# Turning the gates' and head rows' input straight from its table, with the weights loaded in the layer norms and 16 slot scatters placed elsewhere

## The chip, the core and the metric

One core of a Trainium2 chip runs the whole program. A core has TensorE (matrix products, in the rows PE, its weight loads PEld), VectorE (DVE), ScalarE (ACT), GpSimd (POOL) and SyncE (SP, which here only issues transfers). The engines run side by side and meet through semaphores and through barriers at the end of each block. The metric is the device time of one execution in microseconds.

## The reference

2500 nodes with 256 features, 40000 edges, four layers, each on the layer norm of `x` and added to `x`:

```python
x = x + gnn(layernorm(x), edge_attr, src, dst)      # edge MLP, segment sums, node MLP
x = x + ffn(layernorm(x))                           # 16 experts, two per node
x = x + gat(layernorm(x), src, dst)                 # two attention heads over the edges
x = x + slices(layernorm(x))                        # attention over 64 slices
...
logits = x @ gate_w + gate_b; probs = softmax(logits)   # ffn: the gates
top_probs, top_idx = top_k(probs, 2)
...
h = node_feats @ W; s_l = h @ a_l; s_r = h @ a_r        # gat: the head rows, per head
```

## The kernel before

Nodes lie in `x` and `y` as [125 lanes, 20 tiles, 256]. The layers run in stages, one after the other. Each stage is an `nc.Block()`: inside it every engine has its own program, and at its end all engines meet, so that the next stage begins when the last engine is done. What stands around the change, in order:

1. `node_mlp` (L1110). TensorE, ScalarE and VectorE compute; GpSimd issues scatters (`s.place`, L1037, the DMA at L1042).
2. `layer_norm` "ln_b" (L450): `y` from `x`, VectorE with one ScalarE instruction.
3. `begin_node_table` (L1017): SyncE issues the store of `y` to `node_table` and does not wait for it.
4. `moe_gates` (L1286). SyncE loads `gate_w` and `gate_b`. GpSimd copies `y`, two tiles a step, into two alternating buffers `z` (`stage_rows`, L1089, the copy at L1094). TensorE turns each (`turn_rows`, L1099, four transposes a step), ScalarE takes the turned rows from PSUM to `zt`, TensorE multiplies them by the gate weights (L1334), VectorE adds the bias into `logits`. Ten steps; then VectorE makes the softmax and the two best of 16. Behind its copies GpSimd issues scatters.
5. `slots_of_buckets` "mix_sort" (L338): VectorE sorts the 5000 node-expert pairs by expert; GpSimd scatters.
6. a small block on VectorE, and `place_in_slots` "mix_place" (L409): VectorE and TensorE make the list of nodes by slot; GpSimd scatters.
7. `moe_experts` (L1384): 54 blocks of 128 slots. For each GpSimd gathers rows (L1442), SyncE loads an expert's weights, TensorE multiplies; after each gather GpSimd issues up to `per_block` scatters.
8. `moe_combine` (L1569), `layer_norm` "ln_c", then `attention_rows` (L1636): the same steps as in the gates, with SyncE loading six pieces of head weights first, `stage_rows` on GpSimd, the head product (L1691), ScalarE's copies of rows, VectorE's products and sums with `a` (L1725, L1730), and SyncE's stores. Its TensorE program waits for the weights ahead of its first turn, as the gates' does.

The scatters sort the edges by source for the attention stage: 320 in all, each writes 128 rows of `slot_table`. They depend on nothing after the edge stage, and a table of counts at the head of the file deals them to the stages: 56 beside the node MLP, 28 in the gates, 16 in each of the two sorting blocks, the rest in the experts, `per_block = ceil(rest / 54)`. SyncE reads the table back after the experts' last stores.

`all_steps` (L54) writes out steps 0 and 1 and the last two and loops over the ones between, two steps a turn.

```python
PLACED_NODES, PLACED_GATES, PLACED_SORT = 56, 28, 16
...
                pe.wait_ge(in_, 32)
                turn_rows(nc, pe, m, 0, z[0], t_ps[0], staged, turned_in, turned)
                all_steps(pe, one_step)
```

Of the kernel before, what the change touches and what calls it, by code (L numbers as in the profile page):

```python
# [16 lines left out]
P = 128  # L17
# [18 lines left out]
PLACED_NODES, PLACED_GATES, PLACED_SORT = 56, 28, 16  # L36
# [12 lines left out]
ST = 2  # L49
# [400 lines left out]
def layer_norm(nc, sem, m, name, x, y, with_stats=True):  # L450
# [3 lines left out]
    with ExitStack() as ctx:  # L454
# [4 lines left out]
        with nc.Block() as block:  # L459

# [648 lines left out]

def node_mlp(nc, sem, m, io, by_src):  # L1110
# [175 lines left out]
def moe_gates(nc, sem, m, io, r, s):  # L1286


    in_ = sem("gate_in")
    staged = sem("gate_staged")  # L1290
# [6 lines left out]
    with ExitStack() as ctx:  # L1297
        def sb(n, shape, dt=F32):
            return ctx.enter_context(nc.sbuf_tensor(f"gate_{n}", shape, dt))

        w = sb("w", [P, KD, EXPERTS])
        b = sb("b", [LANES, EXPERTS])
        z = [sb(f"z{u}", [LANES, ST, DIM]) for u in range(2)]
# [297 lines left out]
def mixture(nc, sem, m, io, s):  # L1601
# [3 lines left out]
    with ExitStack() as ctx:  # L1605
# [7 lines left out]
        layer_norm(nc, sem, m, "ln_b", m.x, m.y, with_stats=False)  # L1613
        begin_node_table(nc, m)
        moe_gates(nc, sem, m, io, r, s)
# [20 lines left out]
def attention_rows(nc, sem, m, io, sl):  # L1636


    in_ = sem("hrow_in")
    staged = sem("hrow_staged")  # L1640
# [7 lines left out]
    with ExitStack() as ctx:  # L1648
# [3 lines left out]
        w = sb("w", [P, KD, HEADS * HEAD_C])  # L1652
        a = sb("a", [LANES, 2, HEADS * HEAD_C])
        z = [sb(f"z{u}", [LANES, ST, DIM]) for u in range(2)]
# [5 lines left out]
        with nc.Block() as block:  # L1660

            @block.sync
            def _(sp):
                for h, (wd, ad) in enumerate(((io["W1"], io["a1"]), (io["W2"], io["a2"]))):
                    part = slice(h * HEAD_C, (h + 1) * HEAD_C)
                    sp.dma_start(w[:, :, part], wd.rearrange("(k p) c -> p k c", p=P)).then_inc(in_, 16)
                    for side in range(2):
                        sp.dma_start(a[:, side, part], ad[0, side * HEAD_C:(side + 1) * HEAD_C].partition_broadcast(LANES)).then_inc(in_, 16)
# [348 lines left out]
def graph_attention(nc, sem, m, io, r):  # L2017

    with ExitStack() as ctx:
# [4 lines left out]
        layer_norm(nc, sem, m, "ln_c", m.x, m.y, with_stats=False)  # L2024
        attention_rows(nc, sem, m, io, sl)
# [563 lines left out]
```

## Time and profile before

| | |
|---|---|
| median of 3 runs | 2569.01 us (2567.68 to 2577.0) |
| the profiled execution | 2569.14 us, its span 2567.4 us |
| busy share of the span | TensorE 76%, GpSimd 64%, VectorE 55%, ScalarE 43% |
| mean granted TensorE clock | 0.887 of 2.4 GHz |

The profile is one execution, its times are counted from the start of the span. Three views are used below. A line of a timeline has start, duration, engine, line of the kernel, operation, output<-input, how many instructions it merges, and in brackets the idle time of the engine before it and what ended it ("issue" is no wait that the profile shows; PEq, POOLq, SPq are the engines' sequencers). A SyncE line is the issue of a transfer, not the transfer. The view by tile gives a group's count, its shortest, median and longest duration in ns, and its first and last start. A line of the view by stretches has the stretch, its length, the busy us and instruction counts of PE, PEld, DVE, ACT and POOL, the granted clock, the share of DMA time and GB/s.

### The profile page before, as it was taken

Reading aid. Unit: us, or ns where it says so; the run is one execution under the profiler, and the core shown is the slowest. Engines: PE = TensorE matmul, PEld = TensorE weight load, DVE = VectorE, ACT = ScalarE, POOL = GpSimd, SP = SyncE. Lnnn points to the kernel's source line nnn. Section 1 sums busy time; section 2 is a strip of 40 time slices with the busy share of each in tenths; the row PEclk is TensorE's granted clock in tenths of the full one; section 3 lists DMA queues with packets and bytes.
Section 4 is the critical chain, followed back from the end, with each engine's and each line's share of the span. In section 5 each row is a group of like instructions: output and inputs, shape, how many; then the busy total and the mean of one; then the engine's idle time right before and its main releaser. Section 6 shows DMA issues by size and latency. Waiting matters only on the chain. (4 is left out here: it accounts for less than half of the span.)

```text
span 2567.4 us, 42384 instructions
## 1 busy us (share of the span) xinstructions
PE 1948.2 (76%) x12455; PEld 1716.5 (67%) x12456; DVE 1418.8 (55%) x4152; ACT 1093.9 (43%) x2065; POOL 1649.3 (64%) x1454
## 2 busy tenths in 40 slices
PE   2999999999999999976615888882356666661978
PEld 2888888888888888866614777772344444540866
DVE  5576767677766666656434111113655555547874
ACT  1555565556665566542200111110166666651321
POOL 1678888888888888886367777655277777760000
PEclk9999999999999999997757999996677878765988
DMA  7766675666666666656104888883233333361001
GB/s 213 192 164 145 127 137 119 138 131 137 140 139 132 136 137 140 139 95 165 41 1 158 259 272 279 265 269 122 63 106 105 104 104 105 104 90 31 1 10 40
DMA packets 204389, 337.34 MB, mean 131 GB/s; under 512 B 38399, under 2 KB 125164, under 8 KB 203825
## 3 DMA queue, kind: packets, MB, share of 16 engines
q0 software_dynamic: 92320, 142.07, 27.9%
q1 hardware_dynamic: 111105, 193.05, 25.6%
q10 hardware_dynamic: 900, 1.50, 0.3%
q8 instruction: 23, 0.38, 0.1%
q14 instruction: 41, 0.34, 0.0%
HBM read 266.13 MB, written 70.37 MB: 131 GB/s over the span
## 5 line engine op out<-in xcount | busy, mean ns | idle before, releaser
L700 POOL DMA_INDIRECT edge_sums<-edge_agg,edge_slot x316 | 549.5, 1739 | 114.8 <-issue 88.8
L686 POOL DMA_INDIRECT edge_nf<-node_table,edge_node_idx x316 | 332.3, 1052 | 153.0 <-issue 94.5
L1815 POOL DMA_INDIRECT att_got<-head_table,att_idx x352 | 337.1, 958 | 125.1 <-issue 85.0
L494 PE MATMUL edge_e_ps<-edge_w_high,edge_hid_low 128*128 128x256 f32 x1264 | 368.5, 292 | 35.6 <-DVE edge_pre L899 21.0
L1042 POOL DMA_INDIRECT slot_table<-by_src_pair,by_src_row_i x320 | 312.8, 978 | 111.7 <-issue 96.3
L894 DVE TENSOR_TENSOR edge_hid_low<-edge_whole,edge_hid_high 128x512 fp32r<-128x512 f32 x316 | 216.1, 690 | 299.7 <-ACT edge_hid_high L834 299.3
L495 PE MATMUL edge_e_ps<-edge_w_low,edge_hid_high 128*128 128x256 f32 x1264 | 352.5, 279 | 0.0
L496 PE MATMUL edge_e_ps<-edge_w_high,edge_hid_high 128*128 128x256 f32 x1264 | 352.1, 279 | 0.0
L494 PEld LDWEIGHTS edge_e_ps<-edge_w_high,edge_hid_low 128*128 128x128 f32 x1264 | 239.9, 190 | 56.5 <-DVE edge_hid_low L894 29.3
L494 PE MATMUL edge_h_ps<-edge_eat_high,edge_w_low 128*128 128x512 f32 x632 | 252.2, 399 | 24.7 <-DVE edge_eat_low L890 23.9
L1849 PE MATMUL att_s_ps<-att_w,att_hot 128*125 128x258 f32 x704 | 246.4, 511 | 8.4 <-DVE att_hot L1927 8.4
L495 PE MATMUL edge_h_ps<-edge_eat_low,edge_w_high 128*128 128x512 f32 x632 | 249.4, 395 | 0.0
L496 PE MATMUL edge_h_ps<-edge_eat_high,edge_w_high 128*128 128x512 f32 x632 | 249.2, 394 | 0.0
L1498 PE MATMUL moe_h_ps<-moe_xt,moe_w 128*128 128x128 f32 x1728 | 211.7, 282 | 48.7 <-DMA moe_w<-in_L_ffn_w_dram 47.5
L848 ACT ACTIVATE edge_agg<-edge_s_ps 128x1024 f32<-128x1024 f32 x79 | 81.1, 1026 | 393.0 <-PE edge_s_ps L774 379.0
L1498 PEld LDWEIGHTS moe_h_ps<-moe_xt,moe_w 128*128 128x128 f32 x1728 | 203.4, 197 | 58.5 <-DVE moe_xt L1550 24.2
L495 PEld LDWEIGHTS edge_e_ps<-edge_w_low,edge_hid_high 128*128 128x128 f32 x1264 | 239.9, 190 | 0.0
L496 PEld LDWEIGHTS edge_e_ps<-edge_w_high,edge_hid_high 128*128 128x128 f32 x1264 | 239.7, 190 | 0.0
L829 ACT ACTIVATE edge_whole<-edge_h_ps,edge_b 128x512 f32<-128x512 f32 x316 | 217.9, 690 | 48.4 <-PE edge_h_ps L496 32.2
L1890 ACT ACTIVATE att_w<-att_got,att_w 128x128 f32<-128x128 f32 x704 | 215.3, 388 | 2.8
L834 ACT ACTIVATE edge_hid_high<-edge_whole 128x512 fp32r<-128x512 f32 x316 | 199.9, 633 | 10.0
L1849 PEld LDWEIGHTS att_s_ps<-att_w,att_hot 128*125 128x125 f32 x704 | 172.5, 257 | 43.2 <-DVE att_hot L1927 9.3
(340 smaller groups left out, 3780.9 us busy)
## 6 DMA issues: line engine op xcount, KB each, us to landing
moe_w<-in_L_ffn_w_dram SPq DMA_DIRECT2D x162, 512.0 KB
edge_ea<-in_edge_attr_dram SPq DMA_DIRECT2D x77, 448.0 KB
edge_dst_row<-dst_rows SPq DMA_DIRECT2D x79, 256.0 KB, 4.5
routed<-moe_out SPq DMA_DIRECT2D x54, 128.0 KB, 6.4
att_got<-head_table,att_idx POOLq DMA_INDIRECT x352
edge_sums<-edge_zeros SPq DMA_DIRECT2D x8, 640.0 KB
slot_table<-by_src_pair,by_src_row_i POOLq DMA_INDIRECT x320
edge_nf<-node_table,edge_node_idx POOLq DMA_INDIRECT x316
```

The lines of the kernel that those rows point to most:

```text
L494: pe.matmul(out, ll, rh, start=start, stop=False)
L495: pe.matmul(out, lh, rl, start=False, stop=False)
L496: return pe.matmul(out, lh, rh, start=False, stop=stop)
L686: pool.indirect_dma_start(nf[u][:, j, :], None, m.node_table[:, :], bass.IndirectOffsetOnAxis(ap=node_idx[u][:, j:j + 1], axis=0)).then_in ...
L700: pool.indirect_dma_start(m.sums[k][:, :], bass.IndirectOffsetOnAxis(ap=slot[u][:, j:j + 1], axis=0), agg[u][:, j, :], None, compute_op=AL ...
L829: act.activation(whole[c][:], h_ps[:, c % 2, 0:N], ACT.Relu, bias=b1[:, c:c + 1]).then_inc(hid_whole, 1)
L894: nc.vector.tensor_tensor(hidl[:, c, :], whole[c][:], hidh[:, c, :].bitcast(F32), ALU.subtract).then_inc(hid_ready, 1)
L1042: pool.indirect_dma_start(m.slot_table[:, :], bass.IndirectOffsetOnAxis(ap=self.row_i[:, c:c + 1], axis=0), self.pair[:, c, :], None).then ...
L1498: last = nc.tensor.matmul(h_ps[:, c, :], w[:, kd, c * P:(c + 1) * P], xt[u][:, kd, :], start=kd == 0, stop=kd == KD - 1)
L1815: pool.indirect_dma_start(got[v][:, j, :], None, m.head_table[:, :], bass.IndirectOffsetOnAxis(ap=idx[v][:, j:j + 1], axis=0)).then_inc(la ...
L1849: last = nc.tensor.matmul(s_ps[u][0:LANES, j * UN // G, 0:ROW], hot[u][:, j, :], w[u][:, j, :], start=j % (G // UN) == 0, stop=j % (G // U ...
L1890: last = nc.scalar.activation(w[u][:, j, part], got[v][:, j, part], ACT.Copy, scale=w[u][:, j, DIM + h:DIM + h + 1])
```

## The change

The table of counts becomes 62 beside the node MLP, 22 in the gates and 11 in each sorting block: 106 ahead of the experts where there were 116. `per_block` stays 4, so the experts' blocks 0 to 52 get four scatters and block 53 two, where blocks 0 to 50 had four.

`moe_gates` and `attention_rows` lose `stage_rows` and the buffers `z`: TensorE turns the rows out of `y` (`turn_own_rows`), its ten steps are written out, and the first turn stands ahead of the wait for the weights. The weights' tiles move to the callers, and SyncE issues their loads inside the layer norm in front (two for the gates, six for the head rows). ScalarE's and VectorE's programs stay.

```diff
-PLACED_NODES, PLACED_GATES, PLACED_SORT = 56, 28, 16
+PLACED_NODES, PLACED_GATES, PLACED_SORT = 62, 22, 11
...
-def layer_norm(nc, sem, m, name, x, y, with_stats=True):
+def layer_norm(nc, sem, m, name, x, y, with_stats=True, load=None):
...
         with nc.Block() as block:
+
+            if load is not None:
+                @block.sync
+                def _(sp):
+                    load(sp)
...
+def turn_own_rows(nc, pe, m, n, t_ps, turned_in, turned):
+
+    if n >= 2:
+        pe.wait_ge(turned_in, n - 1)
+    for t in range(ST):
+        for k in range(KD):
+            last = nc.tensor.transpose(t_ps[:, k, t * LANES:(t + 1) * LANES], m.y[:, n * ST + t, k * P:(k + 1) * P], m.ident[0:LANES, 0:LANES])
+    last.then_inc(turned, 1)
...
-def moe_gates(nc, sem, m, io, r, s):
+def moe_gates(nc, sem, m, r, s, w, b, in_):
...
-            @block.sync
-            def _(sp):
-                sp.dma_start(w[:], io["gate_w"].rearrange("(k p) e -> p k e", p=P)).then_inc(in_, 16)
-                sp.dma_start(b[:], io["gate_b"].partition_broadcast(LANES)).then_inc(in_, 16)
-
             @block.gpsimd
             def _(pool):
-                stage_rows(nc, pool, m, z, turned, staged)
                 s.place(pool, m, PLACED_GATES)
...
-                        turn_rows(nc, pe, m, n + 1, z[1 - u], t_ps[1 - u], staged, turned_in, turned)
+                        turn_own_rows(nc, pe, m, n + 1, t_ps[1 - u], turned_in, turned)
...
+                turn_own_rows(nc, pe, m, 0, t_ps[0], turned_in, turned)
                 pe.wait_ge(in_, 32)
-                turn_rows(nc, pe, m, 0, z[0], t_ps[0], staged, turned_in, turned)
-                all_steps(pe, one_step)
+                for n in range(STEPS):
+                    one_step(n, n % 2)
...
+        def load_gates(sp):
+            sp.dma_start(gate_w[:], io["gate_w"].rearrange("(k p) e -> p k e", p=P)).then_inc(gate_in, 16)
+            sp.dma_start(gate_b[:], io["gate_b"].partition_broadcast(LANES)).then_inc(gate_in, 16)
+
+        layer_norm(nc, sem, m, "ln_b", m.x, m.y, with_stats=False, load=load_gates)
         begin_node_table(nc, m)
-        moe_gates(nc, sem, m, io, r, s)
+        moe_gates(nc, sem, m, r, s, gate_w, gate_b, gate_in)
...
-def attention_rows(nc, sem, m, io, sl):
+def attention_rows(nc, sem, m, sl, w, a, in_):
...
-            @block.gpsimd
-            def _(pool):
-                stage_rows(nc, pool, m, z, turned, staged)
-
...
-        layer_norm(nc, sem, m, "ln_c", m.x, m.y, with_stats=False)
-        attention_rows(nc, sem, m, io, sl)
+        layer_norm(nc, sem, m, "ln_c", m.x, m.y, with_stats=False, load=load_heads)
+        attention_rows(nc, sem, m, sl, head_w, head_a, head_in)
```

SyncE, from the end of the node MLP to the gates, before:

```order
L1146 UNCONDITIONAL_BRANCH
L1021 UNCONDITIONAL_BRANCH
L1024 DMA node_table<-y 112x5120
L1024 DMA node_table<-y 13x5120
L1019 UNCONDITIONAL_BRANCH
L1314 UNCONDITIONAL_BRANCH
L1316 DMA gate_w<-in_L_ffn_gate_w_dram 128x2x16
L1317 DMA gate_b<-in_L_ffn_gate_b_dram 125x16
```

and now:

```order
L1161 UNCONDITIONAL_BRANCH
L462 UNCONDITIONAL_BRANCH
L1623 DMA mix_gate_w<-in_L_ffn_gate_w_dram 128x2x16
L1624 DMA mix_gate_b<-in_L_ffn_gate_b_dram 125x16
L459 UNCONDITIONAL_BRANCH
L1026 UNCONDITIONAL_BRANCH
L1029 DMA node_table<-y 112x5120
L1029 DMA node_table<-y 13x5120
```

The branches are the borders of blocks. The two gate loads moved from behind the table's store, in the gates' block, to ahead of it, in the layer norm's block.

GpSimd, from the gates to the experts, before:

```order
L1319 UNCONDITIONAL_BRANCH
L1094 COPY gate_z<-y 125x512 x2
...
L1094 COPY gate_z<-y 125x512 x2
L1042 DMA slot_table<-by_src_pair,by_src_row_i 86016x2 x28
L1312 UNCONDITIONAL_BRANCH
L344 UNCONDITIONAL_BRANCH
L1042 DMA slot_table<-by_src_pair,by_src_row_i 86016x2 x16
L342 UNCONDITIONAL_BRANCH
L426 UNCONDITIONAL_BRANCH
L1042 DMA slot_table<-by_src_pair,by_src_row_i 86016x2 x16
L414 UNCONDITIONAL_BRANCH
```

and now:

```order
L1324 UNCONDITIONAL_BRANCH
L1047 DMA slot_table<-by_src_pair,by_src_row_i 86016x2 x22
L1322 UNCONDITIONAL_BRANCH
L344 UNCONDITIONAL_BRANCH
L1047 DMA slot_table<-by_src_pair,by_src_row_i 86016x2 x11
L342 UNCONDITIONAL_BRANCH
L426 UNCONDITIONAL_BRANCH
L1047 DMA slot_table<-by_src_pair,by_src_row_i 86016x2 x11
L414 UNCONDITIONAL_BRANCH
```

The copies are gone, so that the gates' scatters stand first in their block, and each of the three blocks has fewer of them.

## Rows read from the trace of the kernel before

**Rows 1.** Tile view of `slot_table`, 1160 to 1245, then VectorE's timeline.
```profile
L1042 POOL DMA_INDIRECT slot_table<-by_src_pair,by_src_row_i x56: 957/962/1412, 1164.8 to 1237.5; - x56
1243.64 0.75 DVE L1194 BATCH_NORM_STATS2 stats<-x 125x6 f32<-125x256 f32 x2
1245.55 1.43 DVE L473 BATCH_NORM_AGGREGATE ln_b_mv<-stats 125x2 f32<-125x6 f32 x20 [1.15 <-PEq L2519]
```

**Rows 2.** Timelines of VectorE, SyncE, TensorE and GpSimd around the gates' start.
```profile
1247.79 6.55 DVE L479 TENSOR_SCALAR y<-x,ln_b_mv,ln_b_rstd 125x256 f32<-125x256 f32 x20
1254.59 0.75 SPq L1024 DMA_DIRECT2D node_table<-y  x2
1255.82 0.90 SPq L1316 DMA_DIRECT2D gate_w<-in_L_ffn_gate_w_dram  x1
1256.78 1.77 SPq L1317 DMA_DIRECT2D gate_b<-in_L_ffn_gate_b_dram  x1
1265.44 1.93 PE L1106 MATMUL gate_t_ps<-ident,gate_z 125*128 125x125 f32 x8 [22.55 <-DMA gate_b<-in_L_ffn_gate_b_dram]
1255.86 1.17 POOL L1094 COPY gate_z<-y 125x512 f32<-125x512 f32 x2 [17.03 <-POOLq L1019]
```

**Rows 3.** Stretches of the gates, the experts and the head rows.
```profile
1265.40:1290.30 24.90, 24.61 (x120) 24.28 (x120) 1.92 (x10) 7.15 (x11) 10.72 (x14) 0.50 0.01 1
1369.40:1754.90 385.50, 316.87 (x2268) 291.66 (x2268) 60.00 (x108) 53.55 (x109) 250.13 (x258) 0.96 0.81 259
1829.00:1857.00 28.00, 19.51 (x105) 16.75 (x103) 24.41 (x40) 9.91 (x18) 4.52 (x6) 0.93 0.31 93
```

**Rows 4.** Timelines of VectorE and GpSimd, from the gates to the sort.
```profile
1299.32 0.18 DVE L1381 CAST mix_expert<-gate_which 125x20 f32<-125x20 uint32 x1
1282.90 0.98 POOL L1042 DMA_INDIRECT slot_table<-by_src_pair,by_src_row_i  x1 [0.17 <-issue]
1317.10 0.96 POOL L1042 DMA_INDIRECT slot_table<-by_src_pair,by_src_row_i  x1 [0.30 <-issue]
1320.73 0.07 DVE L258 MEMSET mix_sort_ends<- 125x17 f32 x1 [21.24 <-PEq L1312]
```

**Rows 5.** Timelines of GpSimd and VectorE in the expert sort.
```profile
1322.82 2.00 POOL L1042 DMA_INDIRECT slot_table<-by_src_pair,by_src_row_i  x1 [0.31 <-issue]
1341.57 0.96 POOL L1042 DMA_INDIRECT slot_table<-by_src_pair,by_src_row_i  x1 [0.30 <-issue]
1334.96 0.18 DVE L335 TENSOR_SCALAR mix_block_expert<-mix_sort_tile_f 1x54 int32<-1x54 f32 x1
1344.70 0.09 DVE L1623 MEMSET mix_slot_i<- 128x40 int32 x1 [9.56 <-PEq L342]
```

**Rows 6.** Timelines of GpSimd, VectorE and ScalarE at the placement's end.
```profile
1365.63 0.96 POOL L1042 DMA_INDIRECT slot_table<-by_src_pair,by_src_row_i  x1 [0.30 <-issue]
1367.93 0.21 DVE L1629 TENSOR_SCALAR mix_node_of_slot<-mix_place_tables 128x54 int32<-128x54 f32 x1 [0.32 <-PE mix_place_tables L405]
1368.67 1.28 ACT L1529 ACT_TABLE_LOAD   x1 [76.84 <-PEq L414]
```

**Rows 7.** GpSimd's timeline near the experts' end.
```profile
1709.90 0.99 POOL L1442 DMA_INDIRECT moe_rows<-node_table,mix_node_of_slot  x1 [0.62 <-issue]
1717.12 0.96 POOL L1442 DMA_INDIRECT moe_rows<-node_table,mix_node_of_slot  x1 [6.23 <-PE moe_t_ps L1487]
```

**Rows 8.** Timelines of SyncE, TensorE and VectorE at the head rows' start.
```profile
1817.50 0.40 SPq L1666 DMA_DIRECT2D hrow_w<-in_L_gnn_W_dram  x1
1819.18 0.74 SPq L1668 DMA_DIRECT2D hrow_a<-in_L_gnn_a_dram  x2
1823.70 1.93 PE L1106 MATMUL hrow_t_ps<-ident,hrow_z 125*128 125x125 f32 x8 [72.06 <-DMA hrow_a<-in_L_gnn_a_dram]
1830.00 1.71 DVE L1725 TENSOR_TENSOR hrow_prod<-hrow_rows,hrow_a 125x512 f32<-125x512 f32 x2 [12.75 <-ACT hrow_rows L1711]
1832.81 1.28 DVE L1725 TENSOR_TENSOR hrow_prod<-hrow_rows,hrow_a 125x512 f32<-125x512 f32 x2
```

More of the change, by code:

```diff
@@ L1283, in __init__ @@
         self.block_expert = sb("block_expert", [1, MOE_BLOCKS], I32)
-def moe_gates(nc, sem, m, io, r, s):
-    in_ = sem("gate_in")
-    staged = sem("gate_staged")
+def moe_gates(nc, sem, m, r, s, w, b, in_):
     turned = sem("gate_turned")
@@ L1299, in sb @@
             return ctx.enter_context(nc.sbuf_tensor(f"gate_{n}", shape, dt))
-        w = sb("w", [P, KD, EXPERTS])
-        b = sb("b", [LANES, EXPERTS])
-        z = [sb(f"z{u}", [LANES, ST, DIM]) for u in range(2)]
         zt = [sb(f"zt{u}", [P, KD, SW]) for u in range(2)]
@@ L1612, in mixture @@
         node = sb("node", [LANES, items])
-        layer_norm(nc, sem, m, "ln_b", m.x, m.y, with_stats=False)
+        gate_w = sb("gate_w", [P, KD, EXPERTS])
+        gate_b = sb("gate_b", [LANES, EXPERTS])
+        gate_in = sem("gate_in")
+        def load_gates(sp):
+            sp.dma_start(gate_w[:], io["gate_w"].rearrange("(k p) e -> p k e", p=P)).then_inc(gate_in, 16)
+            sp.dma_start(gate_b[:], io["gate_b"].partition_broadcast(LANES)).then_inc(gate_in, 16)
+        layer_norm(nc, sem, m, "ln_b", m.x, m.y, with_stats=False, load=load_gates)
         begin_node_table(nc, m)
-        moe_gates(nc, sem, m, io, r, s)
+        moe_gates(nc, sem, m, r, s, gate_w, gate_b, gate_in)
         slots_of_buckets(nc, sem, m, "mix_sort", r.expert[:].rearrange("p a t -> p (a t)"), items, EXPERTS, MOE_BLOCKS,
@@ L1633, in mixture @@
         moe_combine(nc, sem, m, r)
-def attention_rows(nc, sem, m, io, sl):
-    in_ = sem("hrow_in")
-    staged = sem("hrow_staged")
+def attention_rows(nc, sem, m, sl, w, a, in_):
     turned = sem("hrow_turned")
@@ L1650, in sb @@
             return ctx.enter_context(nc.sbuf_tensor(f"hrow_{n}", shape, dt))
-        w = sb("w", [P, KD, HEADS * HEAD_C])
-        a = sb("a", [LANES, 2, HEADS * HEAD_C])
-        z = [sb(f"z{u}", [LANES, ST, DIM]) for u in range(2)]
         zt = [sb(f"zt{u}", [P, KD, SW]) for u in range(2)]
@@ L1663, in _ @@
             def _(sp):
[L1664 to L1668, printed above, removed]
                 for n in range(STEPS):
@@ L1684, in one_step @@
                     if left(n, 1):
-                        turn_rows(nc, pe, m, n + 1, z[1 - u], t_ps[1 - u], staged, turned_in, turned)
+                        turn_own_rows(nc, pe, m, n + 1, t_ps[1 - u], turned_in, turned)
                     pe.wait_ge(turned_in, n + 1)
@@ L1693, in one_step @@
                     last.then_inc(up, 1)
+                turn_own_rows(nc, pe, m, 0, t_ps[0], turned_in, turned)
                 pe.wait_ge(in_, 96)
-                turn_rows(nc, pe, m, 0, z[0], t_ps[0], staged, turned_in, turned)
-                all_steps(pe, one_step)
+                for n in range(STEPS):
+                    one_step(n, n % 2)
             @block.scalar
@@ L2023, in graph_attention, with load_heads @@
         sl = sb("sl", [LANES, TILES, HEADS])
-        layer_norm(nc, sem, m, "ln_c", m.x, m.y, with_stats=False)
-        attention_rows(nc, sem, m, io, sl)
+        head_w = sb("head_w", [P, KD, HEADS * HEAD_C])
+        head_a = sb("head_a", [LANES, 2, HEADS * HEAD_C])
+        head_in = sem("head_in")
+        def load_heads(sp):
+            for h, (wd, ad) in enumerate(((io["W1"], io["a1"]), (io["W2"], io["a2"]))):
+                part = slice(h * HEAD_C, (h + 1) * HEAD_C)
+                sp.dma_start(head_w[:, :, part], wd.rearrange("(k p) c -> p k c", p=P)).then_inc(head_in, 16)
+                for side in range(2):
+                    sp.dma_start(head_a[:, side, part], ad[0, side * HEAD_C:(side + 1) * HEAD_C].partition_broadcast(LANES)).then_inc(head_in, 16)
+        layer_norm(nc, sem, m, "ln_c", m.x, m.y, with_stats=False, load=load_heads)
+        attention_rows(nc, sem, m, sl, head_w, head_a, head_in)
         sl_parts = sb("sl_parts", [LANES, TILES, 3 * HEADS], BF16)
```

## The prediction

> **What bounds the kernel now.** I read the timeline engine by engine from the end of the node MLP to the start of the attention over edges, because the change touches only that stretch, and then the stretches' busy times. The page's chain of waits covers only the last 2% of the span and says nothing here. Every stage is a block in which all engines meet at the end, so a stage ends with its last engine. The reader is to look, stage by stage, for the engine that ends last.
> - Node MLP: GpSimd's 56 scatters end at 1238.5 to 1238.9 (the last starts at 1237.5 and takes 0.96 to 1.41), VectorE at 1244.39, and the layer norm starts at 1245.55 [rows 1]. VectorE is last, by 5.5 us.
> - Gates: the layer norm ends at 1254.34, SyncE issues the node table's store and, from 1255.82 to 1258.55, the two gate weights; TensorE starts only at 1265.44, released by the landing of `gate_b` [rows 2]. From there TensorE is busy 24.61 of 24.90 us at half clock (0.50, so 1.2 GHz) [rows 3]; VectorE's end of the chain is at 1299.50, and GpSimd's 28 scatters, which stand behind its row copies, run from 1282.90 to 1318.06. The next stage starts at 1320.73 [rows 4]. GpSimd is last by 18.6 us.
> - Expert sort: VectorE ends at 1335.14, GpSimd at 1342.53, the next stage starts at 1344.70 [rows 5]. GpSimd is last by 7.4 us.
> - Placement: GpSimd ends at 1366.59, VectorE at 1368.14, the experts begin at 1368.67 [rows 6]. VectorE is last.
> - Head rows: the stage begins at 1817.50, TensorE at 1823.70, again held by a weight transfer; VectorE begins at 1830.00 [rows 8] and is busy for 24.41 of the 28.0 us from 1829 on [rows 3], so it sets the pace.
>
> Two prices come out of this. A scatter in a quiet stage costs (1317.10 - 1282.90) / 27 = 1.267 us [rows 4], in the node MLP (1237.5 - 1164.8) / 55 = 1.322 us [rows 1]. And a stage that GpSimd ends with scatters hands over late: 2.67 us after the last scatter in the gates [rows 4], 2.17 in the sort [rows 5], against 0.25 (layer norm to table store) [rows 2] and 0.53 (placement to experts) [rows 6] where VectorE is last.
>
> **The change, part by part.**
> *Six more scatters beside the node MLP.* They take 6 x 1.267 to 6 x 1.322 = 7.6 to 7.9 us, so GpSimd ends at 1246.1 to 1246.8, past VectorE's 1244.39. Then GpSimd's late hand-over counts, 2.17 to 2.67, and the second barrier of this place (the old hand-over of 1.16 less 0.53 = 0.63). The layer norm starts at 1248.9 to 1250.1 instead of 1245.55; I take 1249.5, **+4.0 us**, the middle. If the hand-over were no later than VectorE's, it would be 1246.1 + 1.16, +1.7; the range is +1.7 to +4.6.
>
> The slowest of the 56 scatters took 1412 ns against a median of 962 [rows 1], so other work beside them costs GpSimd 0.055 us on the mean scatter. The Trainium skill (SBUF — State Buffer, Who interferes with whom) says that GpSimd and a VectorE instruction in a two-port mode exclude each other for a whole instruction; were every scatter held for a whole VectorE instruction of the layer norm's statistics, 0.38 us [rows 1], six would take 9.9 us by estimate, and the sum would give 2532. The trace shows a seventh of that hold, on the mean.
>
> *Gates.* GpSimd's ten row copies go; TensorE turns the rows from `y` itself, and its first turn waits for nothing but the stage's start; both gate weights are issued by SyncE in the layer norm before. SyncE's issue took 2.7 us [rows 2] and the layer norm lasts 8.8, so it is covered; without that cover it would cost those 2.7. They landed 6.9 us after the issue behind the 2.5 MB table store [rows 2], while the head weights, with nothing ahead, took 3.8 us [rows 8]; so even by the longer wait they land by 1245.7 + 2.7 + 6.9 = 1255.3, before the gates begin. The stage begins at 1255.86, with GpSimd's first copy [rows 2]. TensorE's work per step does not change, so its chain to VectorE's last instruction keeps its 1299.50 - 1265.44 = 34.06 us and ends at 1289.92; with 0.53 the sort starts at 1290.45 instead of 1320.73, **-30.3 us**. GpSimd's 22 scatters start with the stage, need 27.9 us, end at 1283.7 and hand over at 1286.4: under cover by 4.0 us. Writing the loop out can give at most the 0.29 us in which TensorE is not busy [rows 3]; I take 0. If reading `y` while the store also reads it held TensorE until the store has landed (by 1265.4), the gain would be 20.7; the rows don't exclude it, but the one reader of `y` in that time, GpSimd's pair of copies, took its 1.17 us beside the store [rows 2]; I take no loss.
>
> *Sort.* Five scatters fewer, 5 x 1.267: GpSimd ends at 1336.2 and with 2.17 the next stage starts at 1338.4, still after VectorE's 1335.14 + 0.53; **-6.3 us**. At best VectorE becomes last, -9.0.
>
> *Placement.* Here VectorE is last; five fewer scatters free nothing but shared time. **-0.2 us**, from 0 to -0.5.
>
> *Ten scatters later.* 116 stood ahead of the experts, 106 do now. At four a block, blocks 51 to 53 get ten that they did not have. GpSimd idles 6.23 us between two of the last gathers [rows 7], and four scatters need 5.1, so they fit; SyncE reads the table back only behind the experts' last stores. The block without scatters was no shorter (7.2 us between the gathers [rows 7], 385.5 / 54 = 7.1 over the stage [rows 3]), so their packets don't slow the weights. **+0.3 us**, from 0 to all ten exposed, 12.7.
>
> *Head rows.* TensorE starts at 1817.50 instead of 1823.70, 6.2 us; VectorE's first pair of products took 1.71 us beside a GpSimd copy and 1.28 later [rows 8], another 0.4 if that was the copy. VectorE's steps stay the bound afterwards. The six loads took 2.4 us to issue, and the layer norm that now covers them is the same as that before the gates, 8.8. **-6.5 us**, from -6.2 to -6.9.
>
> Sum: +4.0 - 30.3 - 6.3 - 0.2 + 0.3 - 6.5 = **-39.0 us**. The profiled execution took 2569.14 us, its span 2567.4 and 1.7 around it, and the median of the runs is 2569.01, so they are the same to 0.1 us. Forecast: 2569.1 - 39.0 = **2530 us**.
>
> **The rivals.**
> 1. *GpSimd still ends the gates.* It decides from a pitch of (1290.45 - 2.67 - 1255.86) / 22 = 1.45 us a scatter. For it: the node MLP's slowest scatter makes 1.71 us, and in the sort one took 2.00 [rows 5]. Against: 1.267 over 28. At 1.71 throughout GpSimd ends at 1293.5, the stage at 1296.1, which takes back 5.7: 2536; with the table store slowing them further up to 2543.
> 2. *The rows are turned no earlier.* The weights or the store hold TensorE until 1265.4 in the gates: their gain is 20.7, 2540, and 2546 if the head rows gain nothing either. That is the change not doing what it says. Against: the issue moves ahead of the store, as the order shows.
> 3. *The clock rises in the gates.* The granted clock stays at 0.50 through 24.9 us of nearly unbroken TensorE work [rows 3], while the head rows, begun at 1823.70, have 0.93 from 1829 on. If it rose as soon here, eight steps of 2.46 us would halve and VectorE would end 9.8 us earlier, but then GpSimd's 1286.4 ends the stage: 4.0 us more, 2526. The stream of instructions is the same, which speaks against it. The Trainium skill (TensorE: Matmul & The Clock Gate, What's actually happening) says that the throttled state is the default and that activity releases it; by that rule the clock should rise here, and the trace disagrees, with 0.50 to the end.
> 4. *Slower: the experts lose clock.* In that stage TensorE is busy 316.87 of 385.5 us at a mean clock of 0.96 [rows 3], which is 304.2 us at full clock. Below 304.2 / 385.5 = 0.79 TensorE alone sets the pace; at 304.2 / 424.5 = 0.72 the 39 us are gone, and at 0.6 the stage takes 507 us and the kernel 2652. For it: the stage now starts after less idle time, and its blocks pack more into the end. Against: 0.96 now, and unchanged work.
>
> **How the numbers follow.** A measurement tells about 0.5% (13 us) from no change. Forecast 0.77; rival 1 0.08; rival 2 0.05; rival 3 0.04; rival 4 0.04, half of it short of the point from which it loses; the ten scatters exposed, 2543, 0.02. The terms' bounds give 2525 to 2535 where nothing else happens; with rival 3 below and rival 1 and part of rival 2 above, the range is 2522 to 2543. Faster by over 0.5%, that is under 2556: 0.96; within: 0.02; slower: 0.02.
>
> **What would show it.** In the new profile the layer norm before the gates starts about 4 us later than 1245.55, behind GpSimd's last scatter; TensorE's first turn comes within 0.5 us of the gates' start, and the stage lasts some 34.6 us instead of 64.9, VectorE last; the sort lasts 17.7 us instead of 24.0, GpSimd last; the head rows' first turn follows the layer norm by 0.3 us instead of 6.5. The forecast is wrong if GpSimd ends the gates, if TensorE's first turn waits, or if the expert stage's 385 us change by more than 5.

## The result, and the profile after

The changed kernel took 2541.61 us (median of 7 runs, 2534.49 to 2551.23) where the kernel before took 2569.01 in the same series (7 runs, 2564.88 to 2579.31). The ratio is 0.9884, interval [0.9867, 0.9901], so 25 to 34 us are gone. A second series (below, the changed kernel once more) gave 0.9859, [0.9839, 0.9880], 31 to 41 us. The forecast of 39.0 us lies outside the first interval and inside the second, and 2541.6 lies inside the range, near its slow end: the terms' own bounds, 2525 to 2535, do not hold it. The profiled execution took 2538.87 us with a span of 2537.1, and so 30.3 us less than that of before.

The stages, in the order of the prediction. First the end of the node MLP, VectorE, GpSimd and SyncE of after (it answers to [rows 1] and [rows 2]):

```profile
1237.29 0.75 DVE L1209 BATCH_NORM_STATS2 stats<-x 125x6 f32<-125x256 f32 x2
1240.48 0.96 POOL L1047 DMA_INDIRECT slot_table<-by_src_pair,by_src_row_i  x1 [0.30 <-issue]
1247.68 1.43 DVE L478 BATCH_NORM_AGGREGATE ln_b_mv<-stats 125x2 f32<-125x6 f32 x20 [9.64 <-PEq L2530]
1247.64 0.41 SPq L1623 DMA_DIRECT2D mix_gate_w<-in_L_ffn_gate_w_dram  x1
1248.10 0.36 SPq L1624 DMA_DIRECT2D mix_gate_b<-in_L_ffn_gate_b_dram  x1
1256.72 0.76 SPq L1029 DMA_DIRECT2D node_table<-y  x2
```

VectorE ends at 1238.04 and GpSimd's 62nd scatter at 1241.44; the layer norm starts at 1247.68. VectorE idles 9.64 us there, against 1.15 before [rows 1], and 6.24 of them come after GpSimd's last recorded work; no other engine has an instruction between that and the layer norm's block. The weights are issued in 0.82 us beside the layer norm, ahead of the table's store.

Gates and sort of after, on VectorE, TensorE and GpSimd (to [rows 2], [rows 4] and [rows 5]):

```profile
1249.92 6.55 DVE L484 TENSOR_SCALAR y<-x,ln_b_mv,ln_b_rstd 125x256 f32<-125x256 f32 x20
1258.01 1.90 PE L1121 MATMUL gate_t_ps<-ident,y 125*128 125x125 f32 x8 [21.48 <-PEq L1024]
1258.70 0.96 POOL L1047 DMA_INDIRECT slot_table<-by_src_pair,by_src_row_i  x1 [17.27 <-SPq L1322]
1285.20 0.96 POOL L1047 DMA_INDIRECT slot_table<-by_src_pair,by_src_row_i  x1 [0.30 <-issue]
1291.63 0.18 DVE L1386 CAST mix_expert<-gate_which 125x20 f32<-125x20 uint32 x1
1292.38 0.07 DVE L258 MEMSET mix_sort_ends<- 125x17 f32 x1 [0.57 <-PEq L1322]
1306.59 0.18 DVE L335 TENSOR_SCALAR mix_block_expert<-mix_sort_tile_f 1x54 int32<-1x54 f32 x1
1306.87 0.95 POOL L1047 DMA_INDIRECT slot_table<-by_src_pair,by_src_row_i  x1 [0.30 <-issue]
1309.81 0.09 DVE L1636 MEMSET mix_slot_i<- 128x40 int32 x1 [3.05 <-PEq L342]
```

TensorE's first turn waits for nothing but the block's start (its releaser is a border of blocks, not a transfer), GpSimd starts scattering at once and ends at 1286.16, and VectorE ends the stage at 1291.81. From the layer norm's end, 1256.47, to the sort that is 35.9 us instead of 66.4. The sort takes 17.43 us instead of 23.97, GpSimd last.

Three stretches of after, gates, experts and head rows (columns as in [rows 3]):

```profile
1258.00:1283.00 25.00, 24.59 (x120) 24.25 (x120) 2.06 (x11) 7.15 (x11) 18.51 (x20) 0.50 0.31 91
1334.30:1727.60 393.30, 321.07 (x2268) 297.15 (x2268) 59.97 (x108) 53.48 (x109) 259.00 (x268) 0.95 0.80 254
1795.50:1820.50 25.00, 19.56 (x105) 16.83 (x103) 23.98 (x40) 9.91 (x18) 0.00 (x0) 0.98 0.31 94
```

The gates still have a granted clock of 0.50, that is 1.2 GHz, through 24.59 us of TensorE work. The experts take 393.3 us instead of 385.5, at a granted clock of 0.95 instead of 0.96; TensorE is busy 4.2 us longer there with the same 2268 instructions.

The head rows' start and end, TensorE and VectorE of after, and then the end of before (start in [rows 8]):

```profile
1790.18 1.90 PE L1121 MATMUL hrow_t_ps<-ident,y 125*128 125x125 f32 x8 [65.91 <-PEq L459]
1796.44 1.29 DVE L1725 TENSOR_TENSOR hrow_prod<-hrow_rows,gat_head_a 125x512 f32<-125x512 f32 x2 [6.57 <-ACT hrow_rows L1711]
1823.42 0.18 DVE L1750 CAST gat_sl_parts<-gat_sl 125x40 bf16<-125x40 f32 x1 [2.81 <-PEq L1668]
```

```profile
1857.27 0.19 DVE L1750 CAST gat_sl_parts<-gat_sl 125x40 bf16<-125x40 f32 x1 [2.87 <-PEq L1660]
```

The layer norm ahead ends at 1789.88 in after and 1817.25 in before, so the stretch from it to the next stage is 33.54 us instead of 40.02.

**The balance of the two traces.** Node MLP, from the first scatter to the layer norm, +8.01; gates -30.48; sort -6.54; placement -0.22; head rows -6.48: the touched stages give -35.7. The rest does the same work in both and differs nevertheless: up to the first scatter -5.88, experts +7.76, from the head rows to the end +3.55 (combine and layer norms within 0.02). Together -30.3.

### The profile page after: what moved, and what is told of

The parts are those of the page before. It is cut to its first block and busy times, and to the rows that moved or that the text cites. A ratio compares the mean times of both kernels' runs of the same rounds, so it can differ in the third digit from the quotient of the medians.

```text
span 2537.1 us, 42282 instructions
## 1 busy us (share of the span) xinstructions
PE 1946.8 (77%) x12455; PEld 1719.3 (68%) x12456; DVE 1416.1 (56%) x4152; ACT 1092.5 (43%) x2065; POOL 1630.0 (64%) x1434
## 5 line engine op out<-in xcount | busy, mean ns | idle before, releaser
L691 POOL DMA_INDIRECT edge_nf<-node_table,edge_node_idx x316 | 326.9, 1035 | 152.3 <-issue 93.8
L1503 PE MATMUL moe_h_ps<-moe_xt,moe_w 128*128 128x128 f32 x1728 | 216.8, 287 | 55.4 <-DMA moe_w<-in_L_ffn_w_dram 55.2
L1503 PEld LDWEIGHTS moe_h_ps<-moe_xt,moe_w 128*128 128x128 f32 x1728 | 208.8, 201 | 64.4 <-issue 32.7
```

The lines of the kernel that those rows point to most:

```text
L691: pool.indirect_dma_start(nf[u][:, j, :], None, m.node_table[:, :], bass.IndirectOffsetOnAxis(ap=node_idx[u][:, j:j + 1], axis=0)).then_in ...
L1503: last = nc.tensor.matmul(h_ps[:, c, :], w[:, kd, c * P:(c + 1) * P], xt[u][:, kd, :], start=kd == 0, stop=kd == KD - 1)
```

## The experiments

Two things are to be explained: why the node MLP paid 8.0 us for six scatters instead of 4.0, and whether the experts' +7.8 us belong to the change. Theory A: GpSimd's own end of a block, behind its scatters, was as late as VectorE in the node MLP already. The rivals are that the new loads hold the layer norm (B), that the ten later scatters cost the experts 8 us (C), and that the late weights alone held the gates (D).

One table serves all runs. Each entry is read from the kernel's own trace: node MLP from the first scatter to the layer norm, gates from the layer norm's end to the sort, sort, placement up to the experts' first gather, head rows from the layer norm's end; "sum" is those five against before's first trace. "Timed" is the ratio to before with its interval, times before's median. Five rows have no such entry, because these ran once: before_again 2563.31 us, nodes_80 2564.61, none_beside 2578.56, swapped 2583.84, all_ahead 2801.78.

| kernel | node | gates | sort | placem. | heads | sum | timed, us | experts |
|---|---|---|---|---|---|---|---|---|
| before | 80.75 | 66.39 | 23.97 | 24.73 | 40.02 | 0 | | 385.5 |
| before_again | 80.14 | 66.37 | 23.99 | 24.69 | 38.73 | -1.9 | | 383.7 |
| after | 88.76 | 35.91 | 17.43 | 24.51 | 33.54 | -35.7 | -30 (-34 to -25) | 393.3 |
| after_again | 88.26 | 35.92 | 17.43 | 24.49 | 33.55 | -36.2 | -36 (-41 to -31) | 393.8 |
| turns_only | 80.72 | 39.94 | 23.80 | 24.66 | 32.44 | -34.3 | -34 (-38 to -29) | 386.5 |
| counts_only | 89.02 | 58.52 | 17.43 | 24.49 | 39.69 | -6.7 | -6 (-11 to -1) | 381.4 |
| rebalanced | 80.37 | 35.92 | 14.75 | 24.67 | 33.37 | -46.8 | -41 (-47 to -34) | 390.1 |
| loads_only | 80.69 | 57.53 | 23.95 | 24.70 | 33.80 | -15.2 | -13 (-18 to -8) | 390.5 |
| late_loads | 80.72 | 45.04 | 23.92 | 24.66 | 38.79 | -22.7 | -19 (-24 to -13) | 391.8 |
| nodes_80 | 112.64 | 35.92 | 14.65 | 24.32 | 33.14 | -15.2 | | 389.7 |
| all_ahead | 89.34 | 35.94 | 17.43 | 288.67 | 32.94 | | | 385.6 |
| clear_later | 88.81 | 35.90 | 17.44 | 24.50 | 32.38 | -36.8 | -33 (-39 to -27) | 383.5 |
| none_beside | 87.97 | 35.92 | 14.66 | 24.66 | 32.91 | | | 428.4 |
| swapped | 79.62 | 85.64 | 17.37 | 24.51 | 33.03 | | | 393.0 |

**The turns and loads without the counts** (turns_only).

```diff
-PLACED_NODES, PLACED_GATES, PLACED_SORT = 62, 22, 11
+PLACED_NODES, PLACED_GATES, PLACED_SORT = 56, 28, 16
```

> The changed kernel with the scatter counts of before (56, 28, 16, 16): only the turns straight from the rows and the earlier weight loads are left. Theory A (GpSimd holds the node stage's end: its last scatter ends some 6.5 us before the stage does, in before as in after, so six more scatters cost 6 x 1.335 = 8.0 us): the layer norm starts 80.7 us after the first scatter, as before; gates 2.2 + 27 x 1.262 + 0.96 + 2.67 = 39.9 us instead of 66.4, GpSimd last; sort and placement as before; head rows -6.5; together -33 us, about 2536. Rival B (the weight loads in the layer norm's block, not the scatters, put off its start): layer norm 88.7 us after the first scatter, about 2544. Rival C (the experts lose 8 us to the ten later scatters): experts at 385.5 here, as before; if they are at 393 here too, the ten scatters are not it.

Node MLP 80.72, gates 39.94, both as theory A has them to 0.1 us; the layer norm starts 1.14 us after VectorE although the loads stand in its block, so B falls. These edits alone gave 34 us. The experts' 386.5 us are what C expected of this run.

**The counts without the turns and loads** (counts_only): before, with the counts of after.

```diff
-PLACED_NODES, PLACED_GATES, PLACED_SORT = 56, 28, 16
+PLACED_NODES, PLACED_GATES, PLACED_SORT = 62, 22, 11
```

> The kernel before with the scatter counts of after (62, 22, 11, 11) and nothing else. Theory A: layer norm 88.7 us after the first scatter (+8.0), gates 66.4 - 6 x 1.267 = 58.8 (-7.6), sort -6.5, placement -0.2: together -6.3 us, about 2563, and so the scatters' move alone is nearly paid back by the node stage. Rival B: layer norm at 80.7 + 4, together -10. Rival C: experts +8, together +2, about 2571.

The node MLP takes 89.02 us without any of the new loads: the six scatters make it late, by themselves. What gates and sort gain, 7.9 and 6.5 us, is paid back by more than half. The experts take 381.4 us beside the ten later scatters, the shortest of all, which speaks against C; as single traces these two runs don't settle it.

**The counts chosen anew** (rebalanced): after, with a count of its own for the placement.

```diff
-PLACED_NODES, PLACED_GATES, PLACED_SORT = 62, 22, 11
+PLACED_NODES, PLACED_GATES, PLACED_SORT, PLACED_SLOTS = 55, 24, 9, 16
...
-                s.place(pool, m, PLACED_SORT)
+                s.place(pool, m, PLACED_SLOTS)
```

> The changed kernel with the counts 55, 24, 9 and, in the placement, 16 (104 ahead of the experts instead of 106). Theory A: node stage ends with VectorE again, layer norm about 80.3 us after the first scatter (-8.4 against after); gates 35.9 as in after (GpSimd's 24th scatter ends 2.2 + 23 x 1.262 + 0.96 = 32.2 us after the layer norm, VectorE 35.3); sort 15.0 (-2.4); placement 24.6. Against after -10.8, about 2528 where after has 2539 in its profile. Rival B: layer norm no earlier, -2.4 alone. Rival C: experts over 393.

The end of its node MLP, VectorE and GpSimd:

```profile
1232.76 1.46 POOL L1047 DMA_INDIRECT slot_table<-by_src_pair,by_src_row_i  x1 [0.30 <-issue]
1239.04 0.75 DVE L1209 BATCH_NORM_STATS2 stats<-x 125x6 f32<-125x256 f32 x2
1240.93 1.43 DVE L478 BATCH_NORM_AGGREGATE ln_b_mv<-stats 125x2 f32<-125x6 f32 x20 [1.15 <-PEq L2530]
```

VectorE ends the stage again and hands over in 1.15 us. Node MLP and sort are 8.4 and 2.7 us shorter than in after, as expected. Its median, 2530.35 us, is the lowest of the series. It is clearly faster than before. Against after, whose median on the same chip is 2536.19, 5.8 of the 11 us that the stages show appear, but the runs of the two overlap (2522.69 to 2537.81 and 2532.84 to 2539.84), and so do their intervals: that it is faster than after is shown by the stages and not by the timed runs.

**The changed kernel once more** (after_again), unchanged.

> The changed kernel once more, for a second trace and for a time on the same chip as the three others. If the stages that the change doesn't touch differ from trace to trace by chance, the experts take something else than 393.3 us here, in a band that holds before's 385.5, and VectorE's end of the node stage and the stretch after the head rows move by some us too; the touched stages keep 88.8 (first scatter to layer norm), 35.9, 17.4, 24.5 and 33.5 us. Rival C: experts within 2 us of 393.3.

The touched stages repeat within 0.5 us and the experts within 0.5, which is what C expected, so this run by itself left C possible.

**The loads alone, and the turns alone** (loads_only, late_loads). The first is before with the weights loaded in the layer norms, as in the change, here for the gates:

```diff
-        layer_norm(nc, sem, m, "ln_b", m.x, m.y, with_stats=False)
+        layer_norm(nc, sem, m, "ln_b", m.x, m.y, with_stats=False, load=load_gates)
...
-        moe_gates(nc, sem, m, io, r, s)
+        moe_gates(nc, sem, m, r, s, gate_w, gate_b, gate_in)
```

The second is turns_only with the loads put back into the stages:

```diff
-        layer_norm(nc, sem, m, "ln_b", m.x, m.y, with_stats=False, load=load_gates)
+        layer_norm(nc, sem, m, "ln_b", m.x, m.y, with_stats=False)
...
+            @block.sync
+            def _(sp):
+                load(sp)
```

> The kernel before with the gates' and head rows' weights loaded in the layer norms ahead, and nothing else: GpSimd still copies the rows for TensorE, and the counts are 56, 28, 16, 16. Theory A (the copies hold GpSimd's scatters back, and GpSimd ends the gates): TensorE's first turn 2.9 us after the layer norm instead of 11.1, behind the first pair of copies; the scatters still start 17.5 us after that turn, so the gates take 20.4 + 27 x 1.267 + 0.96 + 2.67 = 58 us instead of 66.4 (-8); head rows 35 instead of 40.0 (-5); together -13 us. Rival D (the late weights alone held the stage): gates as with both changes, 40, together -31.

> The changed kernel with the counts of before (56, 28, 16, 16) and the weights loaded again inside the gates and the head rows: only the turns straight from the rows are left. Theory A: the first turn 1.5 us after the layer norm, the first product when the weights have landed, some 11 us after it; VectorE ends 34.06 - 1.9 us later, gates about 44 us instead of 66.4 (-22), GpSimd's 28 scatters (39.9) hidden; head rows about 38 instead of 40.0 (-2); together -24 us. Rival D: gates over 60, together under -5.

TensorE at the gates' start, first in loads_only and with it GpSimd's last copy and first scatter, then in late_loads:

```profile
1261.17 1.90 PE L1111 MATMUL gate_t_ps<-ident,gate_z 125*128 125x125 f32 x8 [14.18 <-POOL gate_z L1099]
1277.82 0.62 POOL L1099 COPY gate_z<-y 125x512 f32<-125x512 f32 x1 [1.80 <-PE gate_t_ps L1111]
1278.60 0.98 POOL L1047 DMA_INDIRECT slot_table<-by_src_pair,by_src_row_i  x1 [0.17 <-issue]
```

```profile
1252.96 1.07 PE L1121 MATMUL gate_t_ps<-ident,y 125*128 125x125 f32 x4 [13.41 <-PEq L1024]
1263.11 1.09 PE L1121 MATMUL gate_t_ps<-ident,y 125*128 125x125 f32 x4 [9.08 <-DMA mix_gate_b<-in_L_ffn_gate_b_dram]
```

In the gates the loads alone give 8.9 us, since the scatters still stand behind copies that keep pace with TensorE; the turns alone give 21.4, and then TensorE waits 9.08 us for the weights; both give 26.5 (turns_only). D falls there. In the head rows, which have no scatters, the loads alone give 6.2 us of the 6.5, and the turns alone 1.2, which before's second trace (38.73) has without any edit. The forecast of 35 for the loads alone was 1.2 too long; the copies cost TensorE less than was thought (its first turn comes 1.0 us after the layer norm, 0.3 in after).

**More scatters beside the nodes** (nodes_80), **all ahead of the experts** (all_ahead), **the first two counts exchanged** (swapped):

```diff
-PLACED_NODES, PLACED_GATES, PLACED_SORT = 62, 22, 11
+PLACED_NODES, PLACED_GATES, PLACED_SORT = 80, 24, 0
```
```diff
-PLACED_NODES, PLACED_GATES, PLACED_SORT = 62, 22, 11
+PLACED_NODES, PLACED_GATES, PLACED_SORT, PLACED_SLOTS = 62, 22, 11, 225
...
-                s.place(pool, m, PLACED_SORT)
+                s.place(pool, m, PLACED_SLOTS)
```
```diff
-PLACED_NODES, PLACED_GATES, PLACED_SORT = 62, 22, 11
+PLACED_NODES, PLACED_GATES, PLACED_SORT = 22, 62, 11
```

> The changed kernel with 80 scatters beside the node MLP, 24 beside the gates and none beside sort and placement (104 ahead of the experts). Theory A: GpSimd ends the node stage, 18 x 1.335 = 24.0 us later, layer norm 88.8 + 24.0 = 112.8 us after the first scatter, or 113.5 if the hand-over behind GpSimd's last scatter grows with the scatters of the stage (1.98 us behind 11, 2.17 behind 16, 2.41 behind 22, 2.67 behind 28: 0.04 us each); if that hand-over is a constant of the stage it stays at 6.24. Sort without scatters ends with VectorE, 15.0 us; placement 24.5.

> The changed kernel with 225 scatters beside the placement instead of 11, so that all 320 stand ahead of the experts and none beside them. Placement: GpSimd ends 214 x 1.267 = 271 us later; the hand-over behind its last scatter is 2 us if it is constant and 10.6 us if it grows by 0.04 us a scatter. Experts: theory A (the weights' transfers set their pace) 380 to 394 us as with scatters; rival C (GpSimd's four scatters hold up the gathers, whose pitch is 6.36 us in the first twenty blocks) under 375.

> The changed kernel with the first two counts exchanged: 22 scatters beside the node MLP and 62 beside the gates. Node stage: VectorE ends it, layer norm 1.15 us after VectorE's last statistics. Gates: GpSimd ends them; its last scatter ends 2.2 + 61 x 1.262 + 0.96 = 80.2 us after the layer norm. If the time from there to the next stage goes with the number of scatters in the stage (0.04 us each over 1.54), the gates take 84.2 us; if it stops growing, as 2.71 us behind 225 in the placement suggests, 82.9; if 62 scatters cost here what they cost in the node stage (5.4 without its second barrier), 85.6. Sort 17.4, placement 24.5, head rows 33 as in after.

GpSimd's last scatter and the first instruction of the next stage, in nodes_80, in swapped (gates to sort) and in all_ahead (placement to experts):

```profile
1269.92 0.95 POOL L1047 DMA_INDIRECT slot_table<-by_src_pair,by_src_row_i  x1 [0.30 <-issue]
1278.59 1.43 DVE L478 BATCH_NORM_AGGREGATE ln_b_mv<-stats 125x2 f32<-125x6 f32 x20 [33.83 <-PEq L2530]
```

```profile
1330.58 0.96 POOL L1047 DMA_INDIRECT slot_table<-by_src_pair,by_src_row_i  x1 [0.30 <-issue]
1336.98 0.07 DVE L258 MEMSET mix_sort_ends<- 125x17 f32 x1 [50.30 <-PEq L1322]
```

```profile
1602.98 0.96 POOL L1047 DMA_INDIRECT slot_table<-by_src_pair,by_src_row_i  x1 [0.30 <-issue]
1606.65 0.99 POOL L1447 DMA_INDIRECT moe_rows<-node_table,mix_node_of_slot  x1 [2.71 <-POOLq L414]
```

Behind 80 scatters 7.72 us pass, behind 62 in the gates 5.44 (the stage's 85.64 us are the third of the three values expected), behind 225 only 2.71. With what the other traces have (1.98 to 1.99 behind 11, 2.16 to 2.18 behind 16, 2.41 behind 22, 2.66 to 2.68 behind 28; in the node MLP, whose end has a second barrier, 5.76 to 5.77 behind 56 and 6.24 to 6.25 behind 62), the time goes with the number of scatters and not with the stage, but not by one slope: 0.04 us a scatter up to 28, 0.08 from there to 80. The straight line of the expectation fell at both ends, and 225 shows that it doesn't go on. That the number decides and not the stage is shown for 62 alone, in two stages; 225 stood only in the placement, so whether its short 2.71 us belong to the number or to that stage isn't separated. The total expected of nodes_80, 112.8 us, came out (112.64) by luck: the hand-over grew by 1.5 us, and the 18 scatters took 22.4 us instead of 24.0.

**The clearing of semaphores moved** (clear_later).

```diff
-        nc.clear_and_free_semaphores(taken)
-        nc.all_engine_barrier()
...
+            if clear is not None:
+                @block.gpsimd
+                def _(pool):
+                    nc.clear_and_free_semaphores(clear)
```

> The changed kernel, counts 62, 22, 11, 11, with the node stage's semaphores cleared by GpSimd inside the layer norm's block instead of between two barriers at the node stage's end. So far the stage ends 5.76, 6.24 and 7.72 us behind GpSimd's last scatter of 56, 62 and 80, but only 1.98 to 2.67 us in the gates and the sort, and 2.71 behind 225 in the placement. If the clearing is what takes longer behind scatters, the layer norm starts 2 to 3 us after GpSimd's last scatter instead of 6.24, 85 us after the first scatter instead of 88.8, and the kernel is 3 to 4 us faster than after. If it is GpSimd's own end of the block, only the second barrier's 0.6 us goes: 5.6 and 88.2.

```profile
1250.07 0.96 POOL L1052 DMA_INDIRECT slot_table<-by_src_pair,by_src_row_i  x1 [0.30 <-issue]
1256.43 1.43 DVE L483 BATCH_NORM_AGGREGATE ln_b_mv<-stats 125x2 f32<-125x6 f32 x20 [10.06 <-PEq L1166]
```

These are GpSimd's last scatter beside the nodes and VectorE's layer norm. 5.40 of 6.24 us remain, where 5.6 was expected if it is not the clearing: the clearing isn't what is late. What is late lies ahead of it, between GpSimd's last scatter and its end of the block. The experts take 383.5 us here with the same instructions that took 393.3 and 393.8 in the two traces of after, which settles that the +7.8 can come about by chance.

**No scatters beside gates, sort and placement** (none_beside), and **before once more** (before_again, unchanged).

```diff
-PLACED_NODES, PLACED_GATES, PLACED_SORT = 62, 22, 11
+PLACED_NODES, PLACED_GATES, PLACED_SORT = 62, 0, 0
```

> The changed kernel with 62 scatters beside the node MLP and none beside gates, sort and placement: 258 are left, five for each of the experts' blocks. Gates 35.9 us as in after, since VectorE ends them; sort 14.7, placement 24.3. A block on GpSimd now takes 1.29 + 5 x 1.262 = 7.6 us, more than the 6.8 us that the weights set, so the last gather starts about 52 x 7.6 = 395 us after the first (359 in after) and the experts take some 425 us; together +30, about 2569. If the experts stay under 400, GpSimd has slack that the pitch of the gathers doesn't show.

> The kernel before once more, for a second trace of it. The stages that the change touches keep 80.7 (first scatter to layer norm), 66.4, 24.0, 24.7 and 40.0 us (all within 0.4); the experts come out between 381 and 394 us, as in the traces of the other kernels, whose experts ran beside the same or nearly the same scatters.

The experts' gathers on GpSimd in none_beside, and the experts' stretch there and in all_ahead, which has none beside them:

```profile
L1447 POOL DMA_INDIRECT moe_rows<-node_table,mix_node_of_slot x54: 960/988/998, 1338.6 to 1734.8; - x54
```

```profile
1338.60:1766.90 428.30, 333.00 (x2268) 306.47 (x2268) 60.01 (x108) 53.06 (x109) 301.12 (x312) 0.92 0.74 233
```

```profile
1606.70:1992.20 385.50, 316.98 (x2268) 293.09 (x2268) 59.97 (x108) 53.46 (x109) 51.10 (x54) 0.96 0.77 258
```

Five scatters a block set the pace of the experts (396 us between first and last gather, 395 expected); four don't, since without any the stage takes 385.6 us, which lies among the times with them. The single run of none_beside, 2578.56 us, is 10 us over the total expected; its stages are 31 us longer than after's, as expected, and 7.6 us of the rest lie ahead of the first scatter, where the traces differ by up to 13 us (1156.4 to 1169.4). Before's second trace ends its node MLP with GpSimd:

```profile
1233.51 1.09 POOL L1042 DMA_INDIRECT slot_table<-by_src_pair,by_src_row_i  x1 [0.31 <-issue]
1238.02 0.75 DVE L1194 BATCH_NORM_STATS2 stats<-x 125x6 f32<-125x256 f32 x2
1240.37 0.77 DVE L473 BATCH_NORM_AGGREGATE ln_b_mv<-stats 125x2 f32<-125x6 f32 x10 [1.59 <-PEq L2519]
```

The layer norm follows VectorE by 1.59 us instead of 1.15, and GpSimd's last scatter by 5.77, the same as in loads_only and late_loads. In before's first trace the last scatter ended at 1238.84; 5.77 more is 1244.6, 0.9 us ahead of the layer norm. So GpSimd's spare was 0.9 us in the first trace, and in the second GpSimd was last. The expectation that the touched stages repeat within 0.4 us held for gates, sort and placement; the node MLP is 0.6 and the stretch of the head rows 1.3 us shorter.

## Why the prediction was right and where it was not

- **Node MLP, +4.0 (range +1.7 to +4.6): wrong, +8.0.** The step that failed is the hand-over. "A stage that GpSimd ends with scatters hands over late" was right, but the 2.17 and 2.67 us of sort and gates, taken with 16 and 28 scatters, were set in for 62, and with the second barrier's 0.63 made 2.8 to 3.3; measured 6.24. From this the reading before it is wrong too: "VectorE is last, by 5.5 us" compared the ends of recorded instructions, and GpSimd's spare was 0.9 us in that trace and less than nothing in the next. With hardly a spare, the scatters show in full: counted from the first, the last one ends 8.5 us later in after, the hand-over behind it grows by 0.5 (5.77 to 6.24), and the spare of 0.9 is taken off. That this is 8.0, as six pitches of 1.335 are, is in part chance. The two prices already differed by 0.5 us over 12 scatters [rows 4, 5]; carried on to 62 by that slope (0.042 us a scatter), they give 4.1 us and with the second barrier 4.7, and a term above +5, outside the range given.
- **The rule on the shared port** (the Trainium skill, SBUF — State Buffer, Who interferes with whom): by a whole hold of 0.38 us for each scatter, six would have cost 9.9 us. The trace disagrees with a hold for every scatter: the pitch is 1.337 us beside the node MLP in after, against 1.262 beside the gates, 0.08 us more.
- **Gates, -30.3: right, -30.5.** TensorE starts with the block, VectorE ends the stage; GpSimd ends at 1286.16 and with the 2.41 us behind 22 scatters would hand over at 1288.6, 3.8 us under cover (4.0 predicted). Rivals 1 and 2 did not happen. Reading `y` beside the store cost nothing: 1.90 us for the first turn, 1.93 before [rows 2].
- **Rival 3, the clock:** the granted clock stayed at 0.50 through the gates, now begun 9.6 us earlier after the layer norm. The rule that activity releases the throttle (the Trainium skill, TensorE: Matmul & The Clock Gate, What's actually happening) isn't borne out in this stage before or after; in the head rows it is, with 0.98.
- **Sort, -6.3: right, -6.5. Placement, -0.2: right, -0.2. Head rows, -6.5: right, -6.5**, and late_loads with loads_only shows that the earlier weights are nearly all of the last. That it is exact to 0.1 us is chance: the head rows as they were took 38.7 to 40.0 us in three traces.
- **Ten scatters later, +0.3: right as far as it can be seen.** The last scatter of after ends at 1697.0, 28 us before SyncE reads the table at 1725.22, and counts_only has the same ten with 381.4 us.
- **The experts.** The text named a change of over 5 us as a sign that it would be wrong, and the profile has +7.8. Over 13 traces with at most four scatters a block, the experts take 381.4 to 393.8 us. The four with GpSimd's row copies have a mean of 385.3, the nine without 389.7; 4.4 us with a standard error of 2.3, worked out from their spread. Chance is shown as possible (383.5 and 393.8 with the same experts' instructions); a part of some us that belongs to the change is not excluded. Rival 4, a loss of clock, is in it on a small scale: TensorE is busy 321.07 us instead of 316.87 at 0.95 instead of 0.96, which is 4.2 of the 7.8 us (the last section shows in which blocks). It isn't all, since after_again has 393.8 us with TensorE busy for 317.52. What the rest is stays open, and with it whether the kernel's gain is nearer to 30 or to 36.
- **The sum.** -39.0 with the one term mended is -35.0; the touched stages measured -35.7, and the timed runs -30 and -36. The range held in part by luck. The bounds of the terms gave 2525 to 2535, and the 2541.6 of the first series lies outside them; what holds it is the room up to 2543, which was made for rivals 1 and 2, and neither happened.

## What to carry to other kernels

An engine's last recorded instruction is not its end of the block: before work is put onto an engine that "has 5 us to spare", look at a stage which that engine does end, with as much work of this kind in it, and read how late the next stage starts. Prices read at one count are not prices at four times the count; two rows that differ already give the slope. And where work is shifted between stages only to level them, the stage that receives it must have room: here the turns and loads were worth 34 us, the shift as made some 2 more, and the shift with the receiving stage left alone 11 more than that, by the stages' times; the timed runs do not separate the three.

## What the runs showed of the hardware

**GpSimd's end behind scatters.** Up to 7.7 us pass between its last scatter and the next stage. The Trainium skill (Perfetto Trace Analysis, DMA Instruction — SWDGE (GPSIMD)) says that the recorded end of such a transfer is when its descriptors are made, not when the data has moved. That is true here too, but it is not the wait: here is the traffic on the DMA queues of after, from 1241.5 to 1243.0 and then from 1243.0 to 1247.5, with the layer norm at 1247.68:

```profile
DMA packets 32, 0.00 MB, mean 1 GB/s; under 512 B 32, under 2 KB 32, under 8 KB 32
q0 software_dynamic: 32, 0.00, 1.8%
```

```profile
DMA packets 0, 0.00 MB, mean 0 GB/s; under 512 B 0, under 2 KB 0, under 8 KB 0
```

The last packets have gone by 1243.0, and nothing moves in the 4.5 us after. What GpSimd does there, why it takes longer behind more scatters, and why not behind 225, no view shows.

**An uneven pace of the experts.** The blocks follow each other unevenly, and differently from trace to trace. VectorE's products of neighbouring blocks near the end of after:

```profile
1690.01 0.69 DVE L1560 TENSOR_TENSOR moe_hid<-moe_silu,moe_h_ps 128x512 f32<-128x512 f32 x1 [3.22 <-PE moe_h_ps L1503]
1701.64 0.69 DVE L1560 TENSOR_TENSOR moe_hid<-moe_silu,moe_h_ps 128x512 f32<-128x512 f32 x1 [9.33 <-PE moe_h_ps L1503]
1707.16 0.69 DVE L1560 TENSOR_TENSOR moe_hid<-moe_silu,moe_h_ps 128x512 f32<-128x512 f32 x1 [3.22 <-PE moe_h_ps L1503]
```

Two blocks come 5.52 us apart (1701.64 to 1707.16) and the pair ahead of that 11.63 (1690.01 to 1701.64), 8.6 on the mean. Before has such steps too: most of its steps are 5.5 to 8 us, the longest 10.0. TensorE's products for the blocks at 1701.64 and, ahead of them, at 1690.01, and the stretches of these products:

```profile
1686.17 3.74 PE L1503 MATMUL moe_h_ps<-moe_xt,moe_w 128*128 128x128 f32 x32
1694.96 6.58 PE L1503 MATMUL moe_h_ps<-moe_xt,moe_w 128*128 128x128 f32 x32 [3.11 <-DMA moe_w<-in_L_ffn_w_dram]
```

```profile
1686.10:1690.00 3.90, 3.90 (x37) 3.88 (x35) 0.42 (x1) 0.98 (x2) 2.38 (x4) 1.00 0.68 221
1694.90:1701.40 6.50, 6.44 (x33) 6.47 (x34) 0.00 (x0) 0.60 (x1) 1.83 (x2) 0.55 0.72 247
```

In the long step stand a wait of 3.11 us for a weight and, behind it, the same 32 products in 6.58 us instead of 3.74: TensorE ran at a granted clock of 0.55 on the mean, close to the lower level of 1.2 GHz, where the block ahead had 1.00. Such blocks, with products of 5.0 to 6.6 us, stand in every trace with at most four scatters a block. Traces with one to three of them have experts of 381.4 to 386.5 us (counts_only has one, its stretch at a clock of 0.98), those with four 385.5 to 393.8 (before and after_again among them), those with five or six 391.8 to 393.3 (after has six). So the clock goes with a part of the spread and not with all of it, and whether the change makes such blocks more frequent isn't shown: the four traces of the changed kernel with these counts or the first two exchanged have three to six.

The experts take 381.4 to 393.8 us with the same instructions in the stage (counts_only and after_again), so a change elsewhere of this size has to be read stage by stage.
